# Four reordered pieces of a graph-attention layer on eight cores: scores, one weight split, weight preparation and one division

## The chip, the cores and the metric

One Trainium2 chip, eight cores, one program; each core computes 8 of the 64 graphs and exchanges nothing with the others. The metric is device microseconds of the slowest core. Engines in the text: TensorE (PE), VectorE (DVE), ScalarE (ACT), GpSimd (POOL), and the SyncE queue (SP), which issues every DMA.

## The reference

```
h   = relu(layernorm(x))                       # x: 64 graphs x 128 nodes x 512
e   = ln1(attn(h Wq, h Wk, h Wv, adj^T) + h)   # 8 heads of 64
n   = ln2(h + attn(h Wq2, e Wek, e Wev, adj))
out = x + ln3(n + gelu(n W1) W2)               # hidden width 2048
```
All in float32, with biases and layernorm gains; scores are masked by the adjacency before each softmax.

## The kernel before

A core takes its 8 graphs as two groups of 4 (512 rows). For each group there are two attention layers ("runs" 0 to 3: group 0 layer 0, group 0 layer 1, group 1 layer 0, group 1 layer 1), and then the feed-forward part of both groups. Each wide product is made of three matmuls on a high and a low part of both operands (hi hi, hi lo, lo hi). The low part is a subtraction: `split_lo` for the attention weights at the start, `turn_lo` for transposed activations, `prep_lo` for feed-forward weights.

One list, `program_steps()`, is written out by hand; every engine walks it in order and picks its own steps, and semaphores join the engines. So the list sets each engine's order. The names that matter:

- A **unit** is one graph and half of its heads (4 of 8); a run has 8 units (`v` = 0 to 7), numbered 0 to 31 over the kernel. The step of a unit holds: `pt` (PE transposes the probabilities of the unit before, L1128, a wait for `exp`), `pt_evac` (ACT copies them back, L775), `exp` (ACT, L786), `scores` (PE, L1119, which serves the next two units in one block of two interleaved halves), `shift` (DVE: four masked maxima of 128 columns, L934, and a subtraction of them, L938), `av` (PE, L1142), `norm` (DVE: reciprocal L946 and product L952, the softmax division), `add_h` (POOL, L654, the residual).
- `scores` of a later unit writes the two PSUM banks that `shift` of earlier units reads, so its second half waits for the maxima of the unit just ahead (`s_masked`).
- **half(n, part)** is half a projection tile on PE: six matmuls of 512 columns (L1059). Tiles of the next stage are spread through the units to cover waits: `L0_HALVES`, `L1_HALVES`. A value tile ("v", "ev") is evacuated by DVE, the others by ACT, behind the second half.
- `ln_row` (DVE statistics L841, then POOL L617 to L621) and `apply` (ACT, L792) are the layernorm of one graph's row block; `turn edge b` (PE, L1028) transposes it and waits for that `apply`.
- **The bridge** is the stretch from the last unit of layer 0 to layer 1: `turn edge 1` to `3` between the "ev" and "ek" tiles, with `turned` (ACT, L714, then DVE).
- **Preparation** of feed-forward weights, 32 pieces in order: `prep_load` (SP; two buffers, so piece i+2 is loaded when `prep_lo` of piece i is done), `prep_hi` (ACT, L808), `prep_lo` (DVE, L970). The last 12 pieces are made in the feed-forward steps, as many in each step f as `PREP_FFN` says; `down(f)` needs piece 16+f.
- **Feed-forward step f**: `gelu` (ACT, L815), `split` (DVE, L977 and L979), `down` (PE, L1078, a wait for `split`).
- **Opening**: DVE and POOL split the first weight `w_v` in four row pieces (L867, L630) while the first graphs are normalised; `open_unit(b, k)` on PE (L1069) needs low piece k.

Of the kernel before, what the change touches and what calls it, by code (L numbers as in the profile page):

```python
# [32 lines left out]
KT = D // P  # L33
# [15 lines left out]
LAYER_UNITS = 2 * GB  # L49
UNITS = 2 * LAYER_UNITS  # L50
# [5 lines left out]
LATE_PIECES = [(i, k) for i in range(EARLY_W, len(W_ORDER)) for k in range(KT)]  # L56
HI_BY = {"pool": [(0, k) for k in range(KT)],
         "act": [(i, k) for i in range(1, len(W_ORDER)) for k in range(KT)]}
LO_BY = {"pool": [(0, 3), (1, 2), (1, 3)]}
LO_BY["dve"] = [(i, k) for i in range(len(W_ORDER)) for k in range(KT) if (i, k) not in LO_BY["pool"]]  # L60
COL = {"q": 0, "k": 1, "q2": 2, "ek": 3, "g1": 4, "b1": 5}
EARLY_UPS = 8
# [26 lines left out]
SCORE_ORDER = tuple((j, par) for j in range(HU) for par in range(2))  # L89
L0_HALVES = ((2, 0, 1, 1, 1, 1, 1, 1), (2, 1, 2, 1, 2, 1, 1, 1))  # L90
L1_HALVES = (3, 2, 2, 2, 2, 2, 2, 3)
PREP_FFN = (1, 1, 2, 1, 2, 1, 1, 1, 1, 1)
FFN_PREPS = sum(PREP_FFN)
N2_TURNS = 9

def attention_steps(g):

    out = []

    def turn(*what):
        out.extend([("turn",) + what, ("turned",) + what])

    first, last = g == 0, g == GROUPS - 1
    halves = []
    prep_no = [0, 0]

    def tiles(kinds, gg=g):
        for kind, m in kinds:
            n = TILE_NO[(kind, gg, m)]  # L110
            halves.extend([(n, 0), (n, 1)])

    def half(count):
        for n, part in halves[:count]:
            out.append(("half", n, part))
            if part == 1:
                out.append(("evac", n))
        del halves[:count]

    def finish(unit):  # L120
        out.extend([("pt", unit), ("pt_evac", unit)])

    def values(unit, next_shift=None):
        out.extend([("av", unit - 1), ("av", unit)])
        if next_shift is not None:
            out.append(("shift", next_shift))
        out.extend([("norm", unit - 1), ("add_h", unit - 1), ("norm", unit), ("add_h", unit)])

    def prep(count):
        for _ in range(count):  # L130
            out.append(("prep_hi", prep_no[0]))
            prep_no[0] += 1

    def prep_lo():
        while prep_no[1] < prep_no[0]:
            out.extend([("prep_lo", prep_no[1]), ("prep_load", prep_no[1] + 2)])
            prep_no[1] += 1

    for u in range(UNITS):
        layer, v = divmod(u, LAYER_UNITS)  # L140
        unit = g * UNITS + u
        run = 2 * g + layer
        if u == 0:
            tiles(L0_TILES[g])
        if u == LAYER_UNITS:
            if last:
                tiles([("up", t) for t in range(EARLY_UPS)], 0)
            else:
                tiles(FIRST_TILES, 1)
        if v == 0:  # L150
            out.append(("scores", unit))
        if v == 0:
            out.append(("shift", unit))
        has_prev = v > 0 or (u == 0 and not first)
        if v == 0 and not has_prev:
            out.append(("shift", unit + 1))
        if u == 6:
            out.append(("turned", "edge", g, 0))
        prep_lo()
        if has_prev:  # L160
            finish(unit - 1)
        if v:
            out.append(("exp", unit))
        if v % 2 == 1:
            out.append(("h_again", run, v // 2))
        if v == 0:
            out.append(("exp", unit))
        if first and u in (5, 7):
            out.append(("relu_x", (u - 5) // 2))
        if (last and u == 2) or (first and u == LAYER_UNITS + 2):  # L170
            out.append(("mask", run + 1))
        if (first and u == LAYER_UNITS) or (last and u == 0):
            out.append(("load_adj", run + 1))
        if first and u in (2, 4):
            out.append(("ln_x", (u - 2) // 2))
        if v in (1, 3, 5):
            out.extend([("scores", unit + 1), ("shift", unit + 1)])
        half(L0_HALVES[g][v] if layer == 0 else 2 if last else L1_HALVES[v])
        if v in (3, 5, 7):
            out.append(("ln_row", run, (v - 3) // 2))  # L180
        if u == 1 and not first:
            out.append(("ln_row", run - 1, 3))
        if v % 2 == 0:
            if v >= 4:
                out.append(("apply", run, v // 2 - 2))
            elif layer == 0 and not first:
                out.append(("apply", run - 1, v // 2 + 2))
        if last:
            prep(1)
        if last and u == 7:  # L190
            out.append(("load_early",))
        if has_prev and v % 2 == 0:
            values(unit - 1, unit + 1)
        if u == 0:
            out.append(("load_h", run, 1))
            if first:
                out.extend([("load_x", 0), ("load_x", 1)])
        if v >= 2 and v % 2 == 0:
            if v // 2 + 1 < GB:
                out.append(("load_h", run, v // 2 + 1))  # L200
            elif not (last and layer == 1):
                out.append(("load_h", run + 1, 0))
        if first and layer == 1 and v == 4:
            out.extend([("prep_load", 0), ("prep_load", 1)])
        if first and u == UNITS - 1:
            out.append(("keep_stats",))
        if layer == 0 and v == 5:
            out.append(("turn", "edge", g, 0))
        if u == LAYER_UNITS - 1:

            tiles(BRIDGE_TILES)
            other = ("h", 1) if first else ("n2", 0)

            def load_x(b):
                if first:
                    out.append(("load_x", b))

            def next_x(step, b):
                if first:
                    out.append((step, b))  # L220

            half(1)
            turn("edge", g, 1)
            finish(unit)
            out.append(("apply", run, 2))
            half(2)
            values(unit)
            out.extend([("load_h", run + 1, 1), ("turn", "edge", g, 2), ("ln_row", run, 3), ("turned", "edge", g, 2)])
            if first:
                out.extend([("turn",) + other + (0,), ("turn",) + other + (1,)])  # L230
            load_x(2)
            load_x(3)
            prep_lo()
            half(2)
            out.append(("apply", run, 3))
            half(2 if last else 1)
            out.append(("turn", "edge", g, 3))
            if last:
                out.extend([("turn",) + other + (0,), ("turn",) + other + (1,)])
            out.append(("turned", "edge", g, 3))  # L240
            if last:
                prep(2)
            half(3)
            out.extend([("turned",) + other + (0,), ("turned",) + other + (1,)])
            prep_lo()
            next_x("ln_x", 2)
            next_x("ln_x", 3)
            half(2)
            next_x("relu_x", 2)
            next_x("relu_x", 3)  # L250
            if last:
                turn(*other, 2)
            half(2)
            if first:
                turn(*other, 2)
            if last:
                turn(*other, 3)
            half(2)
            if first:
                turn(*other, 3)  # L260
            else:
                prep(2)
            half(len(halves))
    if last:
        prep_lo()

        tiles([("up", EARLY_UPS), ("up", EARLY_UPS + 1)], 0)
        for i, (n, part) in enumerate(halves):
            if i == 1:
                finish(unit)  # L270
                out.append(("apply", run, 2))
            elif i == 2:
                values(unit)
            out.append(("half", n, part))
    assert last or not halves
    return out

def ffn_steps():

    out = []
    for f in range(GROUPS * FT):
        g, t = divmod(f, FT)
# [12 lines left out]
            out.append(("down", f))  # L296
        if f == 0:
            out.append(("ln_row", 3, 3))
        if f == 2:
            out.append(("apply", 3, 3))  # L300
        for i in range(PREPS - sum(PREP_FFN[f:]), PREPS - sum(PREP_FFN[f + 1:])):
            out.extend([("prep_hi", i), ("prep_lo", i), ("prep_load", i + 2)])
        if f == N2_TURNS + 1:
# [44 lines left out]
def build(nc, x, adj_by_layer, w, cols, bias_rows, n2, w1, w2, ffn_cols, ffn_rows, out):  # L348
# [10 lines left out]
    with ctx:  # L359
# [479 lines left out]
        def _(dve):  # L839
# [65 lines left out]
            ln_x(3, 3, s_xfirst, 16, h_row)  # L905
            split_lo(0, 2)
            factors_x(3)
            turn_lo("h", 0, 2)
            turn_lo("h", 0, 3)
            for i, k in LO_BY["dve"][KT - 1:]:  # L910
                split_lo(i, k)
                if (i, k) == (1, 1):
                    dve.wait_ge(s_const, 32)
                    for b in range(OPEN_V):
                        evac(TILE_NO[("v", 0, b)])
                elif (i, k) == (3, 3):
                    make_mask(0)
                    make_mask(1)
# [325 lines left out]
```

## Time and profile before

| what | us |
|---|---|
| median of 3 runs | 398.44 (398.42 to 398.81) |
| the profiled execution's own time | 398.46 |
| its span, slowest core | 396.3 |
| spans of the eight cores | 394.3 to 396.3 |
| outside the span (398.46 - 396.3) | 2.2 |

The profile is that of core 2. Times are microseconds from its first instruction. Each row of a timeline gives start, duration, engine, source line, operation, output and input tiles with their shape, and in brackets how long the engine was idle just before and what released it. A matmul's duration runs to its modelled end, and the next one starts before that end.

### The profile page before, as it was taken

The numbers are of one execution on the slowest core, as the hardware profiler recorded it, in microseconds if no ns is written. First come the engines' busy times: TensorE is split into PE (matmuls) and PEld (weight loads), VectorE is DVE, ScalarE is ACT, GpSimd is POOL, SyncE is SP.
The fourth block names the chain that finished last, engine by engine and source line by source line (L and its number), as shares of the span: only waits on it lengthen the run. The fifth ranks groups of instructions, "written<-read, shape, count | busy, mean of one in ns | idle before, by whom it ended". The sixth has DMA issues, their size and how long they took to land. (4 is left out here: it accounts for less than half of the span.)

```text
span 396.3 us, 6537 instructions; the slowest of 8 cores (394.3 to 396.3 us)
## 1 busy us (share of the span) xinstructions
PE 382.7 (97%) x2366; PEld 311.6 (79%) x2366; DVE 232.5 (59%) x628; ACT 178.7 (45%) x319; POOL 104.8 (26%) x143
## 2 busy tenths in 40 slices
PE   6899999999999999999989999999999999999993
PEld 6688778878887878878878787788888888888872
DVE  3743898552555589965366667643893767412166
ACT  4555749643445557857455674532421101111132
POOL 1320035420022233440003342001980219900012
PEclk9999999999999999999999999999999999999999
DMA  7976001310003224270122223537300014000002
GB/s 197 320 227 213 2 28 26 89 47 2 0 28 106 81 86 130 82 213 4 52 81 79 90 72 83 130 86 102 108 0 0 28 53 133 2 0 0 2 0 106
DMA packets 18319, 30.59 MB, mean 77 GB/s; under 512 B 2032, under 2 KB 4080, under 8 KB 18288
## 3 DMA queue, kind: packets, MB, share of 16 engines
q1 hardware_dynamic: 18288, 30.18, 26.4%
q8 instruction: 19, 0.31, 0.3%
q14 instruction: 12, 0.10, 0.1%
HBM read 27.03 MB, written 3.15 MB: 76 GB/s over the span
## 5 line engine op out<-in xcount | busy, mean ns | idle before, releaser
L654 POOL TENSOR_TENSOR row<-row,h_row 128x256 f32<-128x256 f32 x32 | 26.1, 837 | 98.8 <-DVE row L952 98.8
L819 ACT ACTIVATE proj_k<-bank,bias_up 128x512 f32<-128x512 f32 x24 | 16.6, 691 | 78.8 <-PE bank L1059 78.8
L934 DVE CUSTOM_DVE_ANT_0 prob<-bank,mask 128x128 f32<-128x128 f32 x128 | 29.4, 286 | 25.8 <-PE bank L1142 20.1
L1059 PE MATMUL bank<-hT_hi,w_q_hi 128*128 128x512 f32 x96 | 39.4, 410 | 0.0
L1059 PE MATMUL bank<-hT_hi,w_q_lo 128*128 128x512 f32 x96 | 37.6, 392 | 0.0
L1059 PE MATMUL bank<-hT_lo,w_q_hi 128*128 128x512 f32 x96 | 37.5, 390 | 0.0
L977 DVE CAST act_hi<-proj_k 128x512 fp32r<-128x512 f32 x24 | 15.4, 643 | 35.2 <-PE bank L1078 33.9
L775 ACT ACTIVATE prob<-bank 128x512 f32<-128x512 f32 x32 | 19.0, 593 | 18.8 <-PE bank L1128 18.7
L786 ACT ACTIVATE prob<-prob 128x512 f32<-128x512 f32 x32 | 20.1, 629 | 15.0 <-DVE prob L938 14.6
L938 DVE TENSOR_TENSOR prob<-prob,peak 128x512 f32<-128x512 f32 x32 | 22.3, 696 | 1.1
L979 DVE TENSOR_TENSOR act_lo<-proj_k,act_hi 128x512 fp32r<-128x512 f32 x24 | 21.5, 895 | 0.8
L1059 PEld LDWEIGHTS bank<-hT_hi,w_q_hi 128*128 128x128 f32 x96 | 18.0, 188 | 4.2
L1128 PE MATMUL bank<-ident,prob 128*128 128x128 f32 x128 | 20.1, 279 | 1.3 <-ACT prob L786 1.3
L1059 PEld LDWEIGHTS bank<-hT_hi,w_q_lo 128*128 128x128 f32 x96 | 18.0, 188 | 4.0
L1059 PEld LDWEIGHTS bank<-hT_lo,w_q_hi 128*128 128x128 f32 x96 | 18.1, 188 | 3.2
L792 ACT ACTIVATE row<-row,ln_row 128x512 f32<-128x512 f32 x16 | 13.0, 810 | 15.8 <-POOL ln_row L621 15.7
L1059 PE MATMUL bank<-hT_hi,w_k_hi 128*128 128x512 f32 x48 | 19.5, 405 | 0.0
L1059 PE MATMUL bank<-hT_hi,w_k_lo 128*128 128x512 f32 x48 | 18.8, 391 | 0.0
L1059 PE MATMUL bank<-hT_lo,w_k_hi 128*128 128x512 f32 x48 | 18.7, 390 | 0.0
L1128 PEld LDWEIGHTS bank<-ident,prob 128*128 128x128 f32 x128 | 14.5, 140 | 4.5 <-ACT prob L786 1.9
L734 ACT ACTIVATE proj_q<-bank,col 128x512 f32<-128x512 f32 x16 | 10.9, 681 | 10.6 <-PE bank L1059 10.6
L685 POOL TENSOR_TENSOR row<-row,val_v 128x512 f32<-128x512 f32 x3 | 3.8, 1279 | 42.4 <-ACT row L835 42.4
(208 smaller groups left out, 1017.8 us busy)
## 6 DMA issues: line engine op xcount, KB each, us to landing
x_row<-in_ffn_w SPq DMA_DIRECT2D x32, 256.0 KB, 2.8
h_row<-in_x SPq DMA_DIRECT2D x18, 256.0 KB, 2.8
val_v<-in_x SPq DMA_DIRECT2D x8, 256.0 KB, 4.2
x_row<-in_x SPq DMA_DIRECT2D x6, 256.0 KB, 4.2
proj_q<-in_w_v SPq DMA_DIRECT2D x4, 256.0 KB, 7.1
proj_ek<-in_w_q SPq DMA_DIRECT2D x1, 1024.0 KB, 11.9
val_ev<-in_w_k SPq DMA_DIRECT2D x1, 1024.0 KB, 12.7
proj_q<-in_w_q SPq DMA_DIRECT2D x1, 1024.0 KB, 10.8
```

Source lines behind the costliest of these rows:

```text
L654: nc.gpsimd.tensor_tensor(dst, dst, parity_heads(h_row[b % 2][:, :], par), ALU.add).then_inc(s_add, 1)
L734: nc.scalar.activation(dst, tile_bank(n)[:, :], ACT.Identity, bias=bias).then_inc(s_evac[n % 2], 1)
L775: nc.scalar.activation(prob[step[1] % PROBS][:, :], ps_probT[:, :], ACT.Copy).then_inc(s_pt_evac, 1)
L786: nc.scalar.activation(prob[unit % PROBS][:, :], prob[unit % PROBS][:, :], ACT.Exp, scale=SCALE).then_inc(s_exp, 1)
L792: nc.scalar.activation(row[b][:, :], row[b][:, :], ACT.Identity, bias=ln_row[:, b, 1:2], scale=ln_row[:, b, 0:1]).then_inc(s_apply, 1)
L819: nc.scalar.activation(act_f(f), ps_tile[n % 2][:, :], ACT.Gelu, bias=bias_up[:, t:t + 1]).then_inc(s_gelu, 1)
L934: masked = nc.vector.tensor_tensor_reduce(dst[:, j, :], src[:, j, :], mask[layer][:, v // 2, :], 1.0, LOWEST, ALU.add, ALU.max, peak[:, un ...
L938: nc.vector.tensor_tensor(dst, dst, peak[:, unit % 2, :].unsqueeze(2).broadcast_to([P, HU, P]), ALU.subtract).then_inc(s_shift, 1)
L977: nc.vector.tensor_copy(hi, act_f(f)).then_inc(s_act_hi, 1)
L979: nc.vector.tensor_tensor(lo, act_f(f), hi.bitcast(F32), ALU.subtract).then_inc(s_act, 1)
L1059: last = nc.tensor.matmul(ps_tile[n % 2][:, :], lhsT, rhs, start=(k == 0 and i == 0), stop=(k == KT - 1 and i == 2))
L1128: last = nc.tensor.transpose(ps_probT[:, j * P:(j + 1) * P], prob[unit % PROBS][:, j * P:(j + 1) * P], ident[:, :])
```

## The change

- **Scores**: in the steps v = 1, 3, 5 of each run the first `half` of the step is placed ahead of `scores` and `shift`, the rest behind them. A step with no half (run 0, v = 1) stays as it was. So 11 steps change.
- **Opening**: low piece 3 of `w_v` goes from POOL to DVE, between `factors_x(3)` and `turn_lo("h", 0, 2)`.
- **Preparation**: `PREP_FFN` gives one piece to each of the steps 0 to 7 and two to steps 8 and 9; and at the bridge of group 1 `prep_lo` of the pending pieces (10 and 11) stands behind the last tile, ahead of the next unit's `scores` and `shift`, not behind them.
- **Division**: in step v = 6 of layer 0 the two `norm`s (and `add_h`s) stand ahead of `shift` of unit 7.
- **Apply**: `apply(3, 2)` goes from between the last transposes and the first gelu into feed-forward step 1.

```
--- before.py
+++ after.py
@@ -56,7 +56,7 @@
 LATE_PIECES = [(i, k) for i in range(EARLY_W, len(W_ORDER)) for k in range(KT)]
 HI_BY = {"pool": [(0, k) for k in range(KT)],
          "act": [(i, k) for i in range(1, len(W_ORDER)) for k in range(KT)]}
-LO_BY = {"pool": [(0, 3), (1, 2), (1, 3)]}
+LO_BY = {"pool": [(1, 2), (1, 3)]}
 LO_BY["dve"] = [(i, k) for i in range(len(W_ORDER)) for k in range(KT) if (i, k) not in LO_BY["pool"]]
 COL = {"q": 0, "k": 1, "q2": 2, "ek": 3, "g1": 4, "b1": 5}
 EARLY_UPS = 8
@@ -89,7 +89,7 @@
 SCORE_ORDER = tuple((j, par) for j in range(HU) for par in range(2))
 L0_HALVES = ((2, 0, 1, 1, 1, 1, 1, 1), (2, 1, 2, 1, 2, 1, 1, 1))
 L1_HALVES = (3, 2, 2, 2, 2, 2, 2, 3)
-PREP_FFN = (1, 1, 2, 1, 2, 1, 1, 1, 1, 1)
+PREP_FFN = (1, 1, 1, 1, 1, 1, 1, 1, 2, 2)
 FFN_PREPS = sum(PREP_FFN)
 N2_TURNS = 9
 
@@ -122,9 +122,10 @@
 
     def values(unit, next_shift=None):
         out.extend([("av", unit - 1), ("av", unit)])
-        if next_shift is not None:
-            out.append(("shift", next_shift))
-        out.extend([("norm", unit - 1), ("add_h", unit - 1), ("norm", unit), ("add_h", unit)])
+        norms = [("norm", unit - 1), ("add_h", unit - 1), ("norm", unit), ("add_h", unit)]
+        shifts = [] if next_shift is None else [("shift", next_shift)]
+        bridge_next = (unit % UNITS) == LAYER_UNITS - 3
+        out.extend(norms + shifts if bridge_next else shifts + norms)
 
     def prep(count):
         for _ in range(count):
@@ -173,9 +174,13 @@
             out.append(("load_adj", run + 1))
         if first and u in (2, 4):
             out.append(("ln_x", (u - 2) // 2))
+        count = L0_HALVES[g][v] if layer == 0 else 2 if last else L1_HALVES[v]
         if v in (1, 3, 5):
+            half(min(count, 1))
             out.extend([("scores", unit + 1), ("shift", unit + 1)])
-        half(L0_HALVES[g][v] if layer == 0 else 2 if last else L1_HALVES[v])
+            half(count - min(count, 1))
+        else:
+            half(count)
         if v in (3, 5, 7):
             out.append(("ln_row", run, (v - 3) // 2))
         if u == 1 and not first:
@@ -261,6 +266,8 @@
             else:
                 prep(2)
             half(len(halves))
+            if last:
+                prep_lo()
     if last:
         prep_lo()
 
@@ -268,7 +275,6 @@
         for i, (n, part) in enumerate(halves):
             if i == 1:
                 finish(unit)
-                out.append(("apply", run, 2))
             elif i == 2:
                 values(unit)
             out.append(("half", n, part))
@@ -296,8 +302,8 @@
             out.append(("down", f))
         if f == 0:
             out.append(("ln_row", 3, 3))
-        if f == 2:
-            out.append(("apply", 3, 3))
+        if f in (1, 2):
+            out.append(("apply", 3, f + 1))
         for i in range(PREPS - sum(PREP_FFN[f:]), PREPS - sum(PREP_FFN[f + 1:])):
             out.extend([("prep_hi", i), ("prep_lo", i), ("prep_load", i + 2)])
         if f == N2_TURNS + 1:
@@ -905,9 +911,10 @@
             ln_x(3, 3, s_xfirst, 16, h_row)
             split_lo(0, 2)
             factors_x(3)
+            split_lo(0, 3)
             turn_lo("h", 0, 2)
             turn_lo("h", 0, 3)
-            for i, k in LO_BY["dve"][KT - 1:]:
+            for i, k in LO_BY["dve"][KT:]:
                 split_lo(i, k)
                 if (i, k) == (1, 1):
                     dve.wait_ge(s_const, 32)
```

## Rows read from the trace of the kernel before

**Rows 1.** The page: its head, and one group of matmuls (busy, mean ns | idle before).
```profile
span 396.3 us, 6537 instructions; the slowest of 8 cores (394.3 to 396.3 us)
...
L1059 PE MATMUL bank<-hT_hi,w_q_lo 128*128 128x512 f32 x96 | 37.6, 392 | 0.0
```

**Rows 2.** Busy time by stage: stretch and length, each engine's busy (instructions), clock, DMA.
```profile
297.00:381.00 84.00, 84.00 (x372) 69.33 (x371) 36.60 (x54) 12.32 (x17) 22.02 (x20) 1.00 0.08 26
```

**Rows 3.** Timeline of the opening: POOL, DVE, PE.
```profile
13.10 1.28 POOL L630 TENSOR_TENSOR w_v_lo<-proj_q,w_v_hi 128x512 fp32r<-128x512 f32 x1
...
11.86 0.68 DVE L867 TENSOR_TENSOR w_v_lo<-proj_q,w_v_hi 128x512 fp32r<-128x512 f32 x1
...
13.34 1.58 DVE L867 TENSOR_TENSOR w_v_lo<-proj_q,w_v_hi 128x512 fp32r<-128x512 f32 x1
...
15.07 0.47 PE L1069 MATMUL bank<-w_v_hi,hT_hi 128*128 128x512 f32 x1 [0.31 <-DVE w_v_lo L867]
```

**Rows 4.** Timeline of PE, run 0: three blocks of scores.
```profile
47.63 1.16 PE L1119 MATMUL bank<-proj_k,proj_q 64*128 64x128 f32 x16
...
52.68 1.34 PE L1119 MATMUL bank<-proj_k,proj_q 64*128 64x128 f32 x16
...
59.04 1.65 PE L1119 MATMUL bank<-proj_k,proj_q 64*128 64x128 f32 x16
```

**Rows 5.** Timeline of run 1, unit 12: DVE's subtraction and ACT's exponential.
```profile
115.16 0.69 DVE L938 TENSOR_TENSOR prob<-prob,peak 128x512 f32<-128x512 f32 x1
...
117.55 0.62 ACT L786 ACTIVATE prob<-prob 128x512 f32<-128x512 f32 x1
```

**Rows 6.** Timeline of ACT, run 0: ends of its unbroken stretch.
```profile
59.21 0.81 ACT L792 ACTIVATE row<-row,ln_row 128x512 f32<-128x512 f32 x1 [2.01 <-POOL ln_row L621]
...
64.28 0.61 ACT L775 ACTIVATE prob<-bank 128x512 f32<-128x512 f32 x1
```

**Rows 7.** Timeline of run 2's bridge: DVE, POOL, ACT, PE.
```profile
164.84 0.69 DVE L938 TENSOR_TENSOR prob<-prob,peak 128x512 f32<-128x512 f32 x1
...
166.28 0.42 DVE L952 TENSOR_TENSOR row<-bank,recip 128x256 f32<-128x256 f32 x1
...
166.24 1.87 POOL L654 TENSOR_TENSOR row<-row,h_row 128x256 f32<-128x256 f32 x2 [2.61 <-DVE row L952]
...
165.56 0.63 ACT L786 ACTIVATE prob<-prob 128x512 f32<-128x512 f32 x1
...
170.75 0.81 ACT L792 ACTIVATE row<-row,ln_row 128x512 f32<-128x512 f32 x1 [0.87 <-POOL ln_row L621]
...
166.30 0.61 PE L1128 MATMUL bank<-ident,prob 128*128 128x128 f32 x4
...
171.61 0.66 PE L1028 MATMUL bank<-ident,row 128*128 128x128 f32 x4 [0.87 <-ACT row L792]
```

**Rows 8.** Timeline of run 3's first units: ACT, DVE, PE.
```profile
199.18 0.63 ACT L786 ACTIVATE prob<-prob 128x512 f32<-128x512 f32 x1 [4.81 <-DVE prob L938]
...
204.21 0.63 ACT L808 ACTIVATE w_q_hi<-x_row 128x512 fp32r<-128x512 f32 x1 [3.08 <-DMA x_row<-in_ffn_w]
...
200.63 1.29 DVE L970 TENSOR_TENSOR w_v_lo<-x_row,w_v_hi 128x512 fp32r<-128x512 f32 x2
...
200.25 0.60 PE L1128 MATMUL bank<-ident,prob 128*128 128x128 f32 x4
...
205.90 0.66 PE L1128 MATMUL bank<-ident,prob 128*128 128x128 f32 x4 [1.00 <-ACT prob L786]
```

**Rows 9.** Timeline of the feed-forward part's first steps: ACT and PE.
```profile
235.35 0.81 ACT L792 ACTIVATE row<-row,ln_row 128x512 f32<-128x512 f32 x1 [0.97 <-POOL ln_row L621]
...
251.74 0.63 ACT L808 ACTIVATE eT_hi<-x_row 128x512 fp32r<-128x512 f32 x1 [1.84 <-DMA x_row<-in_ffn_w]
...
239.35 0.50 PE L1078 MATMUL bank<-w_ek_hi,act_hi 128*128 128x512 f32 x1 [0.16 <-DVE act_lo L979]
...
254.22 0.50 PE L1078 MATMUL bank<-w_ev_hi,act_hi 128*128 128x512 f32 x1 [0.78 <-DVE act_lo L979]
```

More of the change, by code:

```diff
@@ L58 @@
          "act": [(i, k) for i in range(1, len(W_ORDER)) for k in range(KT)]}
[L59 removed]
+LO_BY = {"pool": [(1, 2), (1, 3)]}
 LO_BY["dve"] = [(i, k) for i in range(len(W_ORDER)) for k in range(KT) if (i, k) not in LO_BY["pool"]]
@@ L91 @@
 L1_HALVES = (3, 2, 2, 2, 2, 2, 2, 3)
-PREP_FFN = (1, 1, 2, 1, 2, 1, 1, 1, 1, 1)
+PREP_FFN = (1, 1, 1, 1, 1, 1, 1, 1, 2, 2)
 FFN_PREPS = sum(PREP_FFN)
@@ L124, in values @@
         out.extend([("av", unit - 1), ("av", unit)])
-        if next_shift is not None:
-            out.append(("shift", next_shift))
-        out.extend([("norm", unit - 1), ("add_h", unit - 1), ("norm", unit), ("add_h", unit)])
+        norms = [("norm", unit - 1), ("add_h", unit - 1), ("norm", unit), ("add_h", unit)]
+        shifts = [] if next_shift is None else [("shift", next_shift)]
+        bridge_next = (unit % UNITS) == LAYER_UNITS - 3
+        out.extend(norms + shifts if bridge_next else shifts + norms)
     def prep(count):
@@ L175, in attention_steps @@
             out.append(("ln_x", (u - 2) // 2))
+        count = L0_HALVES[g][v] if layer == 0 else 2 if last else L1_HALVES[v]
         if v in (1, 3, 5):
+            half(min(count, 1))
             out.extend([("scores", unit + 1), ("shift", unit + 1)])
-        half(L0_HALVES[g][v] if layer == 0 else 2 if last else L1_HALVES[v])
+            half(count - min(count, 1))
+        else:
+            half(count)
         if v in (3, 5, 7):
@@ L263, in attention_steps @@
             half(len(halves))
+            if last:
+                prep_lo()
     if last:
@@ L270, in attention_steps @@
                 finish(unit)
-                out.append(("apply", run, 2))
             elif i == 2:
@@ L298, in ffn_steps @@
             out.append(("ln_row", 3, 3))
-        if f == 2:
-            out.append(("apply", 3, 3))
+        if f in (1, 2):
+            out.append(("apply", 3, f + 1))
         for i in range(PREPS - sum(PREP_FFN[f:]), PREPS - sum(PREP_FFN[f + 1:])):
@@ L907, in _ @@
             factors_x(3)
+            split_lo(0, 3)
             turn_lo("h", 0, 2)
             turn_lo("h", 0, 3)
-            for i, k in LO_BY["dve"][KT - 1:]:
+            for i, k in LO_BY["dve"][KT:]:
                 split_lo(i, k)
```

## The prediction

> **What bounds the kernel now.** I read the head of the page and the busy time by stage first, then PE's waits, then the timeline of every engine around each of those waits. The page and the stages show that TensorE sets the time: in the long feed-forward stretch PE is busy for all of 84.00 us, at a granted clock of 1.00 (the 2.4 GHz level), and starts a matmul of 512 columns every 84.00 / 372 = 0.226 us, although the one in flight is drawn as 0.39 long [rows 1, 2]. So only what keeps PE waiting, or adds to PE, can move the end. Two things help to read a wait. The idle time in brackets counts from the modelled end of the matmul before, so the loss is the bracket plus 0.39 - 0.226 = 0.16; and the first matmul behind a wait lasts about 0.50 and not 0.39, which is another 0.11 [rows 1, 9]. The waits are few and short: 0.31 in the opening [rows 3], stretched scores blocks [rows 4], 0.87 at the bridge of run 2 [rows 7], 1.00 in run 3 [rows 8], 0.16 and 0.78 in the feed-forward part [rows 9]. All else is matmul after matmul. Each part of the change aims at one of these.
>
> **Opening.** DVE's low piece 2 of w_v takes 1.58 while POOL makes piece 3 (13.10 to 14.38); alone the same operation takes 0.68 [rows 3]. PE waits for that piece: 0.31 + 0.16 = 0.47, and the refill [rows 3]. With POOL's piece gone, piece 2 ends at 13.34 + 0.68 = 14.02, 0.9 earlier, and piece 3 costs DVE another 0.68 behind it, so that `turn_lo` 2 comes 0.2 earlier than now (1.58 - 2 x 0.68). PE gets to piece 3 only after two blocks of three matmuls and a transposition, so that is covered; without that cover it would cost 0.68. Everything behind the opening follows PE. Term: **-0.55**; bounds 0 (the 1.58 has another cause) and -0.6.
>
> **Scores behind the first half.** In run 0 a scores block lasts 1.16 where the maxima it waits for are long done, 1.34 and once 1.65 where they are not [rows 4]; of the 11 steps that change, nine are stretched, eight by 0.18 and the 59.04 one by 0.49. With six matmuls (6 x 0.226 = 1.36) in between, the maxima are done and the stretch goes. The price is that the scores come about 1.4 later, and so the next `shift`. In run 1 this is hidden: unit 12's subtraction ends at 115.85, and its exponential starts at 117.55, behind `pt_evac` of the unit before, 1.70 later [rows 5]. Run 3 has the same order with the same two halves a step. So runs 1 and 3 keep their gain, 4 x 0.18 = 0.72. In run 2 the steps v = 1 and 3 keep theirs, 0.36; behind v = 5 DVE runs without a pause up to unit 23's softmax, and a gain of PE is given back there. In run 0 nothing is kept: from 59.21 ACT works without a pause through eight groups up to the copy that ends at 64.89 and lets `av` of unit 5 go, and the `apply` at 59.21 hangs on POOL and DVE, not on PE [rows 6]; so PE comes earlier and waits longer (0.18 + 0.49 = 0.67 lost). PE's extra changes between scores and tiles are not shown apart; in the six steps with two halves there is one more. Bounds: nothing, and a refill of 0.11 each, 0.66 in all [rows 9]. I take 0.1, since a step with one half has as many changes as before. Term: **-1.0**; bounds -1.9 (all nine kept: 8 x 0.18 + 0.49) and -0.3.
>
> **Division ahead of the maxima.** In run 2 the subtraction of unit 23 ends at 165.53, its exponential at 166.19, and PE's `pt` starts at 166.30 with no time to spare [rows 7]. The two divisions that now stand ahead take from 165.53 to 166.70, 1.17 [rows 7]. So the exponential ends at 167.36 and `pt` starts near 167.45: PE waits 1.1 more. What it buys is `apply` of row block 2, on which `turn edge 2` waits 0.87 [rows 7]. That wait is gone, but ACT takes that `apply` only behind the exponential, `h_again`, a preparation, a tile, `turned` and `pt_evac`, all 1.17 later, so it is ready just as PE arrives. Net +0.2 there, and behind it the last divisions and the last `apply` are late by the same amount: another 0.2. In run 0 the exponential had more room, and only ACT's row is later: 0.1. Term: **+0.5**; bounds -0.9 and +1.2.
>
> The order also brings POOL's two additions (1.87 in all, right behind the first division) to the same time as that subtraction [rows 7]. The rows show what such a meeting can do: in the opening DVE's subtraction beside POOL's ended 0.54 behind POOL's and took 0.90 longer than alone [rows 3]. The Trainium skill (SBUF — State Buffer, Who interferes with whom) says that a VectorE operation with two SBUF inputs and a GpSimd operation that reads SBUF exclude each other, the later one standing for the whole of the first. By that rule this sum would end at 395.5, without it at 395.0. The mechanism has its place among the rivals.
>
> **Preparation at the bridge.** The 1.00 at 205.90 is no matter of arithmetic: ACT stands at `prep_hi` 12 for 3.08 until its load lands at 204.21, with the exponential that PE needs queued behind it [rows 8]. The load waited for `prep_lo` 10, which DVE made at 200.63, behind two `shift`s [rows 8]. From that piece's end (half of the pair's 1.29, so 201.3) to 204.21 are 2.9. One `shift` takes some 1.5 (from 199.18, right behind the first, to 200.63), so ahead of both the pair starts 3 earlier and all this moves: ACT's exponential, which now lets PE go at 205.90, would be done near 202.9, and PE gets there at 205.90 - 1.16 = 204.74 [rows 8]. The loss of 1.00 + 0.16 + 0.11 = 1.27 goes. DVE's pair takes 1.29 where it stands now, but part of the first `shift`'s time was a wait for scores, so it delays that `shift` by 0.7; the exponential that now ends at 199.81 ends at 200.5, and PE's `pt` of 200.25 waits 0.35 [rows 8]. Term: **-0.9**; bounds -1.3 and 0.
>
> **Apply and one piece a step.** The first gelu stands behind the `apply` of 235.35, which waited 0.97 and took 0.81 [rows 9]. Without it the gelu, and the function-table load between them, come 1.78 earlier, and `down(0)` loses its 0.16 + 0.16 + 0.11: **-0.43**. The `apply` is needed again only by a transposition in step 11 or so. At 254.22 `down(5)` waits because ACT stands 1.84 at `prep_hi` 26 with the gelu behind it [rows 9]. A piece takes a load of 2.9, 0.63 on ACT and 0.65 on DVE, 4.2, and with two buffers one comes every 2.1 [rows 8]; a step of `down` is 12 x 0.226 = 2.71 of PE. One piece a step fits, two in steps 2 and 4 did not. Piece 16+f is still made four steps ahead of `down(f)`, and steps 8 and 9, with two each, have a tile beside the `down` (5.4 us). Term: **-1.05**; bounds for both -1.6 and -0.4.
>
> **Sum.** -0.55 - 1.0 + 0.5 - 0.9 - 0.43 - 1.05 = -3.4, against the profiled execution's own 398.46, which is within 0.02 of the median of the runs: **395.0**, of its own range 394.3 to 395.8.
>
> **Rivals.**
> - *The late softmax is not paid back.* If ACT's queue behind the exponential of unit 23 runs longer than now, `turn edge 2` waits again and 0.9 more is lost; a like wait at run 0's bridge, whose room no row here shows, may add 0.5. 396.4. For it: ACT's rows there follow each other closely. Against: `ln_row` of that block comes earlier.
> - *The division pays, and run 0 keeps its gain.* If PE is so far behind DVE that `pt` of unit 23 isn't the last to be ready, the +0.5 is nothing and 0.67 of run 0 comes back: 393.8. Against: the 0.03 between subtraction and exponential, and ACT's unbroken stretch [rows 6, 7].
> - *POOL's additions stop the subtraction.* The two additions end at 168.11 now; one `shift` (1.5 to 1.6) earlier they end near 166.5, and the subtraction, due at 164.84 + 1.17 = 166.01, would stand until then: `pt` another 0.5 later, 395.5 [rows 7]. For it: the 1.58 of the opening [rows 3]. Against: an overlap in part costs less than a whole one. The rule cited above is this mechanism.
> - *The waits come back elsewhere.* If the early load lands late or ACT stands for the next one, run 3's 1.27 and the 1.05 of `down(5)` return, and with the late softmax (0.9) the time is 398.2: no change.
> - *Slower: the exponentials are late in every step.* Should the 1.4 by which scores come later not be covered, each of the 11 steps pays what its cover lacks. My sum without the 1.0 of the scores is 396.0, so from 0.22 a step on (2.4 / 11) the change loses; at 0.4 it is 400.4. For it: `pt` of unit 23 had no room. Against: the 1.70 in run 1 [rows 5].
> - A lower clock for the fuller PE would cost more than all this, but 84 us without a gap ran at 1.00 [rows 2]; I give it nothing.
>
> **Chances.** The forecast 0.50, POOL's additions 0.10, late softmax 0.16, division pays 0.13, no change 0.07, slower 0.04. About 0.2% (0.8 us) is what a measurement of this kernel can tell from no change. So faster 0.89, within 0.2% 0.07, slower 0.04. The range that leaves out the last two and the far ends is 393.5 to 396.8.
>
> **What would show it.** Right: piece 2 of w_v on DVE near 0.68, and no wait of PE behind it; scores blocks of 1.16 in runs 1 to 3; a wait at `pt` of unit 23 of about 1 and hardly one at `turn edge 2`; ACT with no 3 us pause in run 3, and a wait of about 0.3 at the first `pt` there; no wait at `down(0)` and `down(5)`. Wrong: `pt` waits behind the moved scores in runs 1 to 3; pauses of ACT for weight loads in other steps; a gain of more than 0.5 in run 0.

## The result, and the profile after

| | before | after |
|---|---|---|
| median of the runs, us | 398.44 (398.42 to 399.46) | 394.61 (394.23 to 396.62) |
| profiled execution, us | 398.46 | 394.38 |
| spans of its eight cores | 394.3 to 396.3 | 391.2 to 392.3 |

The ratio is 0.9905, with a 95% interval of 0.9881 to 0.993: by the medians 3.8 us faster, where 3.4 had been predicted (395.0, range 393.5 to 396.8). Disturbed executions, which took some per cent longer than the rest of the same kernel (447.11 us in one of before), are left out of the medians here and below.

The first stretch, up to the first q tile, ends between 19.4 and 21.1 on the eight cores of before, as the loads land. Behind it the cores of one execution agree within 0.1 in most stretches, and within some 0.5 in the widest (run 2's bridge). So the steps are measured there: in the trace of each core I took the time from the first matmul of one step to the first matmul of another, and then the median over the eight cores.

| stretch, from first matmul to first matmul | before | after | difference | predicted |
|---|---|---|---|---|
| opening: start to first q tile | 20.07 | 19.74 | -0.33 | -0.55 |
| run 0: `scores` 0 to `scores` 8 | 54.54 | 54.75 | +0.22 | +0.1 |
| run 1: `scores` 8 to `pt` 16 | 42.85 | 42.48 | -0.37 | -0.36 |
| run 2: `pt` 16 to `av` 20 | 21.16 | 20.49 | -0.67 | -0.36 |
| run 2's bridge: `av` 20 to `turn edge 3` | 16.07 | 16.50 | +0.44 | +0.4 |
| `turn edge 3` to `pt` 24 | 22.67 | 23.00 | +0.33 | +0.35 |
| run 3: `pt` 24 to `pt` 26 | 9.94 | 8.95 | -0.99 | -1.27 |
| run 3: `pt` 26 to `av` 30 | 24.75 | 24.43 | -0.32 | -0.36 |
| `av` 30 to `down` 1 | 7.13 | 6.70 | -0.43 | -0.43 |
| `down` 1 to `down` 6 | 14.90 | 13.60 | -1.30 | -1.05 |
| `down` 6 to PE's end | 132.90 | 132.89 | 0.0 | 0 |

(The 0.1 that was allowed for the order of PE's work stands in no row.) The length behind the opening, span less the start of the first q tile, has a median of 375.20 before and 372.04 after.

All rows below are of core 2, as those of before, unless the text says otherwise; source lines of ACT and POOL are 6 higher than before, those of DVE and PE 7. First the opening, DVE and PE, against [rows 3]: POOL's subtraction is gone, both of DVE's pieces take their undisturbed time, and PE's first matmul on piece 2 (13.63) has no bracket.

```profile
12.38 0.66 DVE L873 TENSOR_TENSOR w_v_lo<-proj_q,w_v_hi 128x512 fp32r<-128x512 f32 x1
...
13.35 0.68 DVE L873 TENSOR_TENSOR w_v_lo<-proj_q,w_v_hi 128x512 fp32r<-128x512 f32 x1
...
13.63 0.39 PE L1076 MATMUL bank<-w_v_hi,hT_hi 128*128 128x512 f32 x1
```

PE in run 0, against [rows 4]: the scores blocks of 1.34 and 1.65 are 1.16, and 0.69 + 0.16 of it is given back at once, at `av` of unit 5.

```profile
52.57 1.16 PE L1126 MATMUL bank<-proj_k,proj_q 64*128 64x128 f32 x16
...
58.68 1.16 PE L1126 MATMUL bank<-proj_k,proj_q 64*128 64x128 f32 x16
...
63.57 0.69 PE L1149 MATMUL bank<-val_v,prob 128*64 128x65 f32 x16 [0.69 <-ACT prob L781]
```

ACT in run 0, against [rows 6]: the unbroken stretch now runs from 57.83, and the copy that lets `av` 5 go (62.90) stands right behind the copies of `turned` (61.53), which take 1.50 in all.

```profile
57.83 0.82 ACT L798 ACTIVATE row<-row,ln_row 128x512 f32<-128x512 f32 x1 [1.75 <-POOL ln_row L627]
...
61.53 1.50 ACT L720 ACTIVATE proj_ek<-bank,col 128x128 f32<-128x128 f32 x4
62.90 0.61 ACT L781 ACTIVATE prob<-bank 128x512 f32<-128x512 f32 x1
```

Run 2's bridge, against [rows 7], DVE, POOL, ACT and PE: both products are done ahead of the subtraction of 163.87; `pt` of unit 23 waits 0.84 + 0.16 for the exponential behind it; `apply` (168.78) has lost its idle 0.87, and so has `turn edge 2` (169.72).

```profile
162.57 0.42 DVE L959 TENSOR_TENSOR row<-bank,recip 128x256 f32<-128x256 f32 x1
...
163.87 0.69 DVE L945 TENSOR_TENSOR prob<-prob,peak 128x512 f32<-128x512 f32 x1
...
162.53 1.43 POOL L660 TENSOR_TENSOR row<-row,h_row 128x256 f32<-128x256 f32 x2 [1.04 <-DVE row L959]
...
164.60 0.63 ACT L792 ACTIVATE prob<-prob 128x512 f32<-128x512 f32 x1 [1.24 <-DVE prob L945]
...
168.78 0.83 ACT L798 ACTIVATE row<-row,ln_row 128x512 f32<-128x512 f32 x1
...
165.28 0.66 PE L1135 MATMUL bank<-ident,prob 128*128 128x128 f32 x4 [0.84 <-ACT prob L792]
...
169.72 0.66 PE L1035 MATMUL bank<-ident,row 128*128 128x128 f32 x4
```

The first units of run 3, against [rows 8], DVE, ACT and PE: the pair of pieces (195.13) now lies ahead of the shift, `prep_hi` 12 (199.15) finds its load there, the exponential of unit 25 ends at 200.78, and PE's `pt` of unit 25 (203.27) comes 2.5 later without a wait. What is new is the bracket at `pt` of unit 24.

```profile
195.13 1.28 DVE L977 TENSOR_TENSOR w_v_lo<-x_row,w_v_hi 128x512 fp32r<-128x512 f32 x2
...
199.15 0.62 ACT L814 ACTIVATE w_q_hi<-x_row 128x512 fp32r<-128x512 f32 x1
...
200.15 0.63 ACT L792 ACTIVATE prob<-prob 128x512 f32<-128x512 f32 x1
...
198.70 0.66 PE L1135 MATMUL bank<-ident,prob 128*128 128x128 f32 x4 [0.17 <-ACT prob L792]
...
203.27 0.60 PE L1135 MATMUL bank<-ident,prob 128*128 128x128 f32 x4
```

Busy time from 233 to 252, over `down` 0 to 5 (the columns are those of [rows 2]), and ACT's longest pause for a load there: against [rows 9] PE is busy for all of it, and ACT's pauses for loads hold nobody up.

```profile
233.00:252.00 19.00, 19.00 (x91) 15.65 (x88) 14.34 (x27) 10.04 (x18) 3.72 (x5) 1.00 0.35 92
```
```profile
249.30 0.63 ACT L814 ACTIVATE eT_hi<-x_row 128x512 fp32r<-128x512 f32 x1 [2.02 <-DMA x_row<-in_ffn_w]
```

### The profile page after: what moved, and what is told of

Read it like the earlier page. It is cut to its first block and busy times, and to the rows that moved or that the text cites. A ratio compares the mean times of both kernels' runs of the same rounds, so it can differ in the third digit from the quotient of the medians.

```text
span 392.3 us, 6537 instructions; the slowest of 8 cores (391.2 to 392.3 us)
## 1 busy us (share of the span) xinstructions
PE 380.7 (97%) x2366; PEld 309.6 (79%) x2366; DVE 231.2 (59%) x629; ACT 177.7 (45%) x319; POOL 103.9 (26%) x142
## 5 line engine op out<-in xcount | busy, mean ns | idle before, releaser
L792 ACT ACTIVATE prob<-prob 128x512 f32<-128x512 f32 x32 | 20.2, 630 | 19.5 <-DVE prob L945 19.4
L959 DVE TENSOR_TENSOR row<-bank,recip 128x256 f32<-128x256 f32 x32 | 13.6, 424 | 2.3 <-DVE recip L953 0.5
```

The costliest lines, as they stand in the source:

```text
L792: nc.scalar.activation(prob[unit % PROBS][:, :], prob[unit % PROBS][:, :], ACT.Exp, scale=SCALE).then_inc(s_exp, 1)
L959: nc.vector.tensor_tensor(parity_heads(row[b][:, :], par), src[:, :, 0:HD], recip[:, par, :].unsqueeze(2).broadcast_to([P, HU, HD]), ALU.m ...
```

## The experiments

Eleven kernels: ten are the changed kernel with an edit, kernel 2 is the kernel before with one, and kernels 9 and 10 join edits of others. The length behind the opening (the median over the eight cores) tells more than the time, since the opening differs by a few tenths, on single cores by more, from one execution to the next.

| kernel | time, us | ratio to before (95%) | behind the opening, us |
|---|---|---|---|
| before | 398.44 | | 375.20 |
| changed | 394.61 | 0.9905 (0.9881 to 0.993) | 372.04 |
| 1 division behind | 394.53 | 0.9894 (0.9874 to 0.9914) | 371.85 |
| 2 division alone | 399.38 | 1.0023 (0.9999 to 1.0047) | 376.24 |
| 3 scores first | 395.63 | 0.9918 (0.9898 to 0.9938) | 373.12 |
| 4 low pieces apart | 394.79 | 0.9899 (0.9876 to 0.9922) | 372.19 |
| 5 low pieces behind | 395.38 | 0.9940 (0.9924 to 0.9956) | 372.72 |
| 6 two pieces a step | 395.79 | 0.9948 (0.9932 to 0.9963) | 373.16 |
| 7 piece on POOL | 395.32 | 0.9934 (0.9921 to 0.9946) | 372.36 |
| 8 `turned` late | 393.30 | 0.9880 (0.9863 to 0.9897) | 370.03 |
| 9 both (4 and 8) | 392.06 | 0.9836 (0.9809 to 0.9863) | 369.64 |
| 10 both, division behind | 392.94 | 0.9863 (0.9830 to 0.9895) | 370.08 |
| 11 apply early | 395.62 | 0.9937 (0.9912 to 0.9962) | 372.86 |

The runs of before beside these had medians of 398.6 (1 to 4), 397.9 (5 to 8) and 398.3 (9 to 11).

**1. Division behind the shift again.**
```
-        out.extend(norms + shifts if bridge_next else shifts + norms)
+        out.extend(shifts + norms)
```

> The changed kernel with the divisions of step v = 6 behind the next unit's shift again, all else as changed. My theory (the division ahead of the maxima costs time): PE's wait at pt of unit 23 (0.84 in the changed kernel) goes, the wait at turn edge 2 comes back at about 0.8, and turn edge 2 starts some 0.2 to 0.3 earlier against the start of run 2; with the like step of run 0 the kernel is 0.2 to 0.5 faster than changed, 394.1 to 394.4. Rival (the division pays): turn edge 2 waits for its apply longer than what pt gains, since PE now comes earlier by the moved scores; 0.5 to 1.2 slower, 395.1 to 395.8.

PE's rows: no bracket at `pt` of unit 23 (164.47), 0.80 at `turn edge 2`.
```profile
164.47 0.60 PE L1135 MATMUL bank<-ident,prob 128*128 128x128 f32 x4
...
169.67 0.66 PE L1035 MATMUL bank<-ident,row 128*128 128x128 f32 x4 [0.80 <-ACT row L798]
```
Behind the opening it is 0.19 shorter than the changed kernel, about 0.1 in run 0 and 0.1 at the bridge; by the whole time the two can't be told apart. But the bridge holds a wait at `av` 21 that this edit does not touch, and that is 0.12 longer here by the median of the cores (experiment 4 tells why); from `av` 21 to `turn edge 3` kernel 1 takes 15.50 and the changed kernel 15.72. So the division costs 0.2 by the whole length and 0.3 without that wait: the sign was right, and the 0.5 too much.

**2. Division alone, on the kernel before.**
```
-        if next_shift is not None:
-            out.append(("shift", next_shift))
...
+        out.extend(norms + shifts if bridge_next else shifts + norms)
```

> The kernel before with nothing but the divisions ahead of the shift in step v = 6 of layer 0. My theory: pt of unit 23 waits about 1.1, turn edge 2 no longer (0.87 before), so turn edge 2 starts 0.2 later, turn edge 3 up to 0.2 later, run 0 0.1: 0.2 to 0.5 slower than before, 398.6 to 398.9. Rival (it pays): pt does not wait, 0.87 and more is gained, 397.5.

```profile
167.28 0.66 PE L1129 MATMUL bank<-ident,prob 128*128 128x128 f32 x4 [0.84 <-ACT prob L787]
...
171.70 0.66 PE L1029 MATMUL bank<-ident,row 128*128 128x128 f32 x4
```
PE shows the same exchange: a wait at `pt` 23, none at `turn edge 2`. By stretches this costs 0.17 there and 0.12 in run 0. Another 0.26 follows at `turn edge 3`, whose `apply` is now late: it ends 6.17 behind the start of `turn edge 2`, where it was 5.21 (last section). That is 0.55 in all. The rest of the 1.0 lies elsewhere, 0.28 at `down` 5 and 0.1 at `av` 21, and no row ties it to the edit. No sign of the rival.

**3. Scores ahead of the step's tiles again.**
```
         if v in (1, 3, 5):
-            half(min(count, 1))
             out.extend([("scores", unit + 1), ("shift", unit + 1)])
-            half(count - min(count, 1))
-        else:
-            half(count)
+        half(count)
```

> The changed kernel with scores and shift of the steps v = 1, 3, 5 ahead of the whole step's tiles again. My theory (the moved scores are worth 1.0, all of it in runs 1 to 3): the scores blocks there last 1.34 again and not 1.16, run 1 and run 3 are 0.35 longer each, run 2 0.3 to 0.6 up to its turn edge 2, run 0 the same length: 395.5 to 395.8. First rival (run 0 gains as well): 0.7 more, 396.3. Second rival (the stretch is only PE's form of a wait that DVE or ACT ends elsewhere): the same time as changed, 394.6.

Behind the opening 1.08 longer, and where the theory had it: run 1 0.35, run 2 0.65 up to `av` 20, run 3 0.32 behind `pt` 26. Of run 2's 0.65 the `av` of unit 21 had given 0.31 back. Run 0 is 0.1 shorter, not longer: what its scores lose, `av` 5 no longer waits. A scores block of run 1, PE:
```profile
111.46 1.34 PE L1122 MATMUL bank<-proj_ek,proj_q 64*128 64x128 f32 x16
```

**4. Only one low piece ahead of the shifts of run 3.**
```
-    def prep_lo():
-        while prep_no[1] < prep_no[0]:
+    def prep_lo(count=2):
+        for _ in range(min(count, prep_no[0] - prep_no[1])):
...
+        if v == 0 and last and layer == 1:
+            prep_lo()
         if v == 0 and not has_prev:
             out.append(("shift", unit + 1))
...
             if last:
-                prep_lo()
+                prep_lo(1)
```

> The changed kernel with prep_lo of piece 10 ahead of shift of unit 24, as changed, but prep_lo of piece 11 between the shifts of units 24 and 25. My theory (the first shift of run 3 is late by the two pieces ahead of it, and only piece 10 has to be early, for the load of piece 12): PE's wait of 0.33 at pt of unit 24 goes, none comes at pt of unit 25, 0.3 faster than changed, 394.3. Rival (the load of piece 13 is the one that matters): ACT stands for it in the first units of run 3 and a wait of 0.3 to 1 comes back, 394.6 to 395.3.

```profile
199.61 0.60 PE L1137 MATMUL bank<-ident,prob 128*128 128x128 f32 x4
...
204.12 0.60 PE L1137 MATMUL bank<-ident,prob 128*128 128x128 f32 x4
```
PE's two `pt` (units 24 and 25) have no bracket; from `turn edge 3` to `pt` 26 it is 0.4 shorter than changed. The time does not show it, because in this execution all eight cores lost at least 0.36 more than most of the changed kernel's at `av` 21, and 0.14 more ahead of it (median), where the two programs don't differ. That wait has two usual sizes. Two cores of the changed kernel's own profile have the longer one, too, and ACT's rows tell why: on core 0 `prep_hi` stands 0.36 for its load, on core 4 it does not, and `av` 21 comes 0.36 later on core 0.
```profile
155.88 0.63 ACT L814 ACTIVATE w_k_hi<-x_row 128x512 fp32r<-128x512 f32 x1 [0.36 <-DMA x_row<-in_ffn_w]
```
```profile
155.67 0.62 ACT L814 ACTIVATE w_k_hi<-x_row 128x512 fp32r<-128x512 f32 x1
```
So the local gain is shown and the time left open here; kernel 9 settles it.

**5. Both low pieces behind the shifts.**
```
             half(len(halves))
-            if last:
-                prep_lo()
```

> The changed kernel with prep_lo of pieces 10 and 11 behind the first two shifts of run 3 again. My theory (the load of piece 12 waits for prep_lo of piece 10): ACT stands some 3 us at prep_hi of piece 12 again, PE's wait of about 0.9 at pt of unit 25 comes back and the 0.33 at pt of unit 24 goes, so 0.6 to 0.9 slower than changed, 395.2 to 395.5. Rival (the load is not what ACT waited for, the two pieces only delay the shift): 0.3 faster, 394.3.

ACT stands 2.89 for the load again, and PE 0.79 + 0.16 at `pt` 25 behind it:
```profile
202.07 0.63 ACT L812 ACTIVATE w_q_hi<-x_row 128x512 fp32r<-128x512 f32 x1 [2.89 <-DMA x_row<-in_ffn_w]
...
203.76 0.66 PE L1133 MATMUL bank<-ident,prob 128*128 128x128 f32 x4 [0.79 <-ACT prob L790]
```
From `turn edge 3` to `pt` 26 it is 0.96 + 0.04 - 0.33 = 0.67 longer. The load is the cause; the part is worth 0.67 and not 0.9.

**6. Two pieces in steps 2 and 4.**
```
-PREP_FFN = (1, 1, 1, 1, 1, 1, 1, 1, 2, 2)
+PREP_FFN = (1, 1, 2, 1, 2, 1, 1, 1, 1, 1)
```

> The changed kernel with two pieces again in the feed-forward steps 2 and 4 and one in 8 and 9; the apply stays moved. My theory (two pieces a step don't fit between two downs): ACT stands at prep_hi 26 again, down 5 waits about 0.8 and down 3 and 4 a little; 1.1 to 1.3 slower than changed, 395.7 to 395.9. Rival (ACT comes to these steps earlier now, by the apply, and has the time): 0 to 0.4 slower, 394.6 to 395.0.

```profile
247.87 0.63 ACT L814 ACTIVATE eT_hi<-x_row 128x512 fp32r<-128x512 f32 x1 [1.83 <-DMA x_row<-in_ffn_w]
...
250.34 0.50 PE L1085 MATMUL bank<-w_ev_hi,act_hi 128*128 128x512 f32 x1 [0.75 <-DVE act_lo L986]
```
ACT and PE wait as before [rows 9], though the apply is gone from ahead of the first gelu. Of the 1.12 that it takes longer, 1.05 lies between `down` 1 and `down` 6, and 0.1 at `av` 21, which the edit does not touch. The rival falls.

**7. Low piece 3 of w_v on POOL.**
```
-LO_BY = {"pool": [(1, 2), (1, 3)]}
+LO_BY = {"pool": [(0, 3), (1, 2), (1, 3)]}
...
-            split_lo(0, 3)
```

> The changed kernel with low piece 3 of w_v on POOL again. My theory (POOL's subtraction beside DVE's makes the latter 0.9 longer and PE waits for it): piece 2 on DVE lasts about 1.6 again, PE waits 0.3 for it, the first q tile comes 0.3 to 0.55 later than in the changed kernel, and all behind it lasts the same: 394.9 to 395.2. Rival (the opening is set by when the loads land, which differs by core by up to 1.7): the same time as changed within 0.2.

The first q tile comes at 20.28 (median), 0.54 later than in the changed kernel. Over all kernels the 24 cores with the piece on POOL have a median of 20.28 and the 80 with it on DVE one of 19.82. Counted from PE's first matmul of the opening, which leaves out most of what the loads do, the medians are 10.99 and 10.59. So the gain is 0.4 to 0.5, near the predicted 0.55. On five of the eight cores a piece on DVE takes 1.58 or 1.59 beside POOL's, as in [rows 3]; DVE and POOL of core 1:
```profile
12.71 1.58 DVE L873 TENSOR_TENSOR w_v_lo<-proj_q,w_v_hi 128x512 fp32r<-128x512 f32 x1
...
12.46 1.28 POOL L636 TENSOR_TENSOR w_v_lo<-proj_q,w_v_hi 128x512 fp32r<-128x512 f32 x1
```
In the changed kernel none takes more than 0.98. On the other three cores, core 2 among them, the form differs: POOL's piece runs earlier, and the piece on which PE waits is the one before, which takes 0.89 to 1.05 and starts beside POOL's cast of the high part. DVE, POOL and PE of core 2:
```profile
11.38 0.89 DVE L873 TENSOR_TENSOR w_v_lo<-proj_q,w_v_hi 128x512 fp32r<-128x512 f32 x1
...
11.12 0.62 POOL L641 CAST w_v_hi<-proj_q 128x512 fp32r<-128x512 f32 x1 [0.33 <-DMA proj_q<-in_w_v]
...
12.42 0.47 PE L1075 MATMUL bank<-w_v_hi,hT_hi 128*128 128x512 f32 x1 [0.32 <-DVE w_v_lo L873]
```
Such a meeting with the cast makes PE wait in the changed kernel, too, on three of its cores, so not all of the opening's wait went with POOL's piece. What the expectation missed is behind the opening: 0.32 longer and not the same, 0.24 of it at `turn edge 3` (last section).

**8. The first `turned` of each bridge later.** Its copy on ACT and its split on DVE get steps of their own:
```
-        if u == 6:
-            out.append(("turned", "edge", g, 0))
...
             out.append(("exp", unit))
+        if u == 6:
+            out.append(("turned_hi", "edge", g, 0))
...
             values(unit - 1, unit + 1)
+        if u == 6:
+            out.append(("turned_lo", "edge", g, 0))
```

> The changed kernel with the first turned step of each bridge moved: its copy on ACT goes behind pt_evac of unit 5 (21) and the exponential of unit 6 (22), its split on DVE behind the shift of unit 7 (23). My theory (the 1.5 us copy on ACT ahead of pt_evac is what av of unit 5 and of unit 21 wait for, and the 1.1 us split on DVE is what makes the subtraction of unit 23, and so pt of unit 23, late): the waits of 0.85 at av 5, 0.3 to 0.6 at av 21 and 1.0 at pt 23 go, 1.5 to 2.2 faster than changed, 392.4 to 393.1. Rival (ACT and DVE have as much to do as before, so the copy only meets the next wait: turn edge 1, or turn edge 2 behind the later apply): 0 to 0.6 faster, 394.0 to 394.6.

ACT, run 0: the copy for `av` 5 stands ahead of the 1.50 now (61.44, against 62.90). PE, run 0 and run 2: no bracket at `av` 4 and 5, which are drawn as one group, and none at `pt` 23. (An idle time of 0.10, too short for a bracket, is left there; kernel 10 shows what it costs.)
```profile
61.44 0.58 ACT L783 ACTIVATE prob<-bank 128x512 f32<-128x512 f32 x1
...
62.43 1.50 ACT L722 ACTIVATE proj_ek<-bank,col 128x128 f32<-128x128 f32 x4
```
```profile
62.11 1.15 PE L1151 MATMUL bank<-val_v,prob 128*64 128x65 f32 x32
...
163.13 0.65 PE L1137 MATMUL bank<-ident,prob 128*128 128x128 f32 x4
```
Behind the opening 2.01 shorter than changed: 0.84 at `av` 5, 0.26 at `av` 21, 0.75 at `pt` 23, and a few hundredths in each of some others. So run 0's gain from the scores was held up by one copy in ACT's queue, and `pt` 23's wait by DVE's split of the same step as much as by the division: its second half stood ahead of unit 23's subtraction (163.87 in the changed kernel) and now stands behind it (161.72). DVE in the changed kernel, then in this one:
```profile
159.94 0.69 DVE L867 TENSOR_TENSOR eT_lo<-proj_ek,eT_hi 128x512 fp32r<-128x512 f32 x1
```
```profile
162.78 0.69 DVE L869 TENSOR_TENSOR eT_lo<-proj_ek,eT_hi 128x512 fp32r<-128x512 f32 x1
```
The edit moves the copy and the split together. Which of them ends which wait is read from the rows; they were not moved one at a time.

**9. Both.** The edits of 4 and 8, the one in the preparation and the one in the `turned` steps.
```
+                prep_lo(1)
...
+            out.append(("turned_hi", "edge", g, 0))
```

> The changed kernel with both the moved first turned step of each bridge and prep_lo of piece 11 between the first two shifts of run 3. My theory (the two act on different waits): the 2.0 of the one, behind the opening, and the 0.3 of the other add up: 2.3 less behind the opening than changed, 392.2 to 392.8. Rival (with PE earlier, the load of piece 12 or 13 lands too late for ACT and the wait at pt of unit 25 returns): no better than the moved step alone, 392.5 to 393.3.

They add up: 2.40 less behind the opening than changed, of which 0.41 from `turn edge 3` to `pt` 26 and the rest where kernel 8 had it. At 392.06 this is the fastest kernel of the case, 1.6% below before. `av` 21 starts 0.52 behind `av` 20 on all eight cores. In kernel 8 it does so as well, even on core 7, where ACT stands 0.88 for the load: with ACT's copy out of the way the late load does no harm there.

**10. Both, with the division behind the shift.** On kernel 9 the edit of 1.
```
+        out.extend(shifts + norms)
```

> As the run before it, and with the divisions behind the shift. My theory (the price of the division was paid at pt of unit 23; with DVE earlier 0.25 of it is left, and turn edge 2 has a wait of its own to lose): at pt 23 0.25 less, at turn edge 2 0.7 to 1.0 more, so 0.5 to 0.7 slower than the run before it, 392.8 to 393.4: the division ahead now pays. Rival (the order is still a loss, as it was in the changed kernel): 0.2 faster.

```profile
168.13 0.66 PE L1039 MATMUL bank<-ident,row 128*128 128x128 f32 x4 [0.74 <-ACT row L802]
```
0.27 is gained at `pt` 23 and 0.82 lost at `turn edge 2`: 0.44 longer than kernel 9. The order that costs 0.2 to 0.3 in the changed kernel, the divisions ahead, gains 0.4 here.

**11. The apply ahead of the first gelu again.**
```
                 finish(unit)
+                out.append(("apply", run, 2))
...
-        if f in (1, 2):
+        if f == 2:
```

> The changed kernel with apply of row block 2 of run 3 again between the last transposes and the first gelu. My theory (the first gelu stands behind it): down 0 waits 0.16 again and down 1 follows, together 0.4 slower, nothing at down 5: 395.0. Rival (ACT has the time, since PE is the bound): no change; or, if the feed-forward pieces need ACT's early start, a wait at down 3 to 5 as well, 0.8 to 1.2 slower.

```profile
232.75 0.82 ACT L799 ACTIVATE row<-row,ln_row 128x512 f32<-128x512 f32 x1 [1.32 <-POOL ln_row L628]
...
236.75 0.50 PE L1086 MATMUL bank<-w_ek_hi,act_hi 128*128 128x512 f32 x1 [0.52 <-DVE act_lo L987]
```
0.82 longer: 0.67 at `down` 0 and 0.11 at `down` 1, nothing at `down` 3 to 5. Both expectations missed: the theory the size (0.4), the rival the place (its 0.8 to 1.2 was to come with waits at `down` 3 to 5). `down` 0 waits 0.52 where the kernel before had 0.16 [rows 9]: with the scores moved PE comes earlier to this place, and the apply, which waits for POOL, does not, so that part of run 3's gain would have ended here. (The difference between 0.78 and 0.43 is 0.35, run 3's gain behind `pt` 26 is 0.32; that these are the same was not tried.)

## Why the prediction was right, and where its sizes were off

- **Bound.** PE is the bound, and only its waits count: right. From `down` 6 on, 132.9 us, nothing moved.
- **Opening, -0.55.** Right in mechanism, and near in size (0.54 in kernel 7, 0.46 over all cores, 0.40 counted from PE's first matmul). The two profiles themselves show only 0.33, since the loads move the opening by more than that.
- **Scores, -1.0.** Right: 1.08 in kernel 3, run 1 and run 3 to 0.04. In run 2 the parts were off and the sum came right by chance: v = 5 keeps its gain as well, and `av` 21, with the refill behind it, gives 0.31 back (-0.67 + 0.31 = -0.36, the predicted -0.36). That 0.31 stands in the bridge's row above, which so agrees with its +0.4 by chance, too. That run 0 keeps nothing was right, and so was its reason, ACT's stretch of copies: kernel 8 takes one of them out of the way and gets 0.84 back.
- **Division, +0.5.** The mis-sized term. The first part was right: +1.05 at `pt` 23, -0.94 at `turn edge 2`, +0.1 in run 0. What failed is the step "behind it the last divisions and the last `apply` are late by the same amount": `turn edge 3` starts 5.98 behind `turn edge 2`, as before (5.96), so that 0.2 did not come. The `apply` is late, but there was room: it ended 5.21 behind `turn edge 2` before and ends at 5.81 now. The cost is 0.2 to 0.3. In kernel 2 that step did come, with 0.26, and the whole cost there was 0.55. What took it away in the changed kernel is another part of the change, the low piece of the opening: kernel 7, which takes that part back, has 0.24 there again (last section). The prediction had no term for this.
- **Preparation, -0.9.** Right in mechanism, too large: 0.67. The new wait at `pt` 24 was 0.33 against 0.35. The wait taken away was put at 1.00 + 0.16 + 0.11, and measured 0.95 (median) to 1.09 (core 2). The 0.11 is what a matmul of 512 columns takes longer behind a wait; at a `pt` of four blocks of 128 the rows show 0.66 against 0.60.
- **Apply, -0.43, and one piece a step, -1.05.** 0.43 and 1.30 by the table. `down` 3, 4 and 6 each had a refill or a small wait (0.08 to 0.13) that the sum left out. Taken back alone, the pieces cost 1.05 (kernel 6) and the apply 0.78 (kernel 11), so the two are not worth the same apart as together.
- **The rivals.** The late softmax was paid back: `turn edge 2` has no bracket. The waits did not come back elsewhere, and no step of runs 1 to 3 became slower. POOL's additions did not stop the subtraction: they took 1.43 and not 1.87, and ended at 163.96, 0.09 into it. The four maxima stand in between, and the prediction had used the 1.87 of a meeting that the new order does away with. In kernel 1, as before, the additions meet `prep_lo`, DVE and POOL:

```profile
164.67 0.90 DVE L977 TENSOR_TENSOR w_k_lo<-x_row,w_k_hi 128x512 fp32r<-128x512 f32 x1
...
164.29 1.87 POOL L660 TENSOR_TENSOR row<-row,h_row 128x256 f32<-128x256 f32 x2 [2.61 <-DVE row L959]
```
DVE's piece takes 0.90 and not 0.68, the two additions 1.87 and not 1.43. If they took turns, the first addition would end at 164.29 + 1.43 / 2 = 165.0, the piece some 0.6 later at 165.6 (the row: 165.57), and the second addition at 165.6 + 0.7 = 166.3 at the latest (the row: 166.16). The Trainium skill (SBUF — State Buffer, Who interferes with whom) has this exclusion of a VectorE operation with two SBUF inputs and a GpSimd operation that reads SBUF, with the earlier one going first. The rows agree with it within 0.15; the rival failed on when the two meet, not on the rule.

The median came out 0.4 below 395.0, and the profiled execution (394.38) 0.6. Behind the opening, 3.16 was gained against the predicted 2.85. That the sum is so near is in part luck: the division (0.2 to 0.3 too dear) and the pieces (0.25 too little by the table) err to one side, the preparation (0.23 too much) to the other. The rest is put down to the slowest core, which sets the time: before, this was a core whose opening ended 1.0 late (21.09 against 20.07), and which core and how much differs by execution. That was not tried further.

## What to carry to other kernels

A wait at the bound engine belongs to the item at the end of another engine's queue. Before an operation is moved, write down that queue as it stands in the stretch: here one copy of 1.5 us ahead of a small one held back 0.84 of gain in run 0. The worth of an order depends on the waits around it. The same division cost 0.2 to 0.3 with one neighbour and gained 0.4 with another, so an edit that was judged once is judged again after the next one.

## What the runs showed of the hardware

DVE makes a pause of 0.46 between two of its own operations, with no other engine as its releaser, and an edit far ahead in its list moves it. In before, 2 and 7, the kernels with the low piece of the opening on POOL, it stands on all eight cores between the last statistics of run 2 and the operation that sums them up. In the ten others, whose DVE list is one operation longer from the opening on, there is none here, but one of 0.46 or 0.47 on all eight cores at a product of run 3. DVE of before, of kernel 7 and, twice, of the changed kernel:
```profile
173.89 0.18 DVE L843 BATCH_NORM_AGGREGATE mv_row<-st_row 128x2 f32<-128x6 f32 x1 [0.46 <-DVE st_row L841]
```
```profile
173.59 0.18 DVE L849 BATCH_NORM_AGGREGATE mv_row<-st_row 128x2 f32<-128x6 f32 x1 [0.46 <-DVE st_row L847]
```
```profile
172.59 0.18 DVE L849 BATCH_NORM_AGGREGATE mv_row<-st_row 128x2 f32<-128x6 f32 x1
...
227.53 0.42 DVE L959 TENSOR_TENSOR row<-bank,recip 128x256 f32<-128x256 f32 x1 [0.46 <-DVE recip L953]
```
The last `apply` of run 2 hangs on that operation, and `turn edge 3` on the `apply`. PE feels the pause only where the divisions stand ahead and have used up the room: in before the `apply` ends 0.75 ahead of `turn edge 3`, in the changed kernel 0.17 ahead. In kernels 2 and 7, with both, `turn edge 3` starts 6.22 behind `turn edge 2` on all eight cores; in all others it is 5.96 to 5.98 (medians). ACT and PE of kernel 7, then of the changed kernel:
```profile
175.72 0.81 ACT L798 ACTIVATE row<-row,ln_row 128x512 f32<-128x512 f32 x1 [3.14 <-POOL ln_row L627]
...
176.58 0.66 PE L1034 MATMUL bank<-ident,row 128*128 128x128 f32 x4
```
```profile
174.71 0.81 ACT L798 ACTIVATE row<-row,ln_row 128x512 f32<-128x512 f32 x1 [2.79 <-POOL ln_row L627]
...
175.70 0.60 PE L1035 MATMUL bank<-ident,row 128*128 128x128 f32 x4
```
The runs show that the pause moves when DVE's list gets one operation longer ahead of it. What causes it stays open.
